# A graph network kernel: first transposes of a dense group one step later, the router's constant by VectorE, 256 columns sorted early, tables of 136, 476 and 170 columns

## The chip, the cores and the metric

The kernel runs on one core of a Trainium2 chip. The metric is the device time of one launch in microseconds (us), as the median of a few runs. The core has five instruction streams that work side by side and meet at semaphores: TensorE (PE, with its weight loads shown apart as PEld), VectorE (DVE), ScalarE (ACT), GpSimd (POOL) and SyncE (SP). DVEq, ACTq, POOLq and SPq are their sequencers, where waits and DMA issues show.

## The reference, cut to what matters

```python
# x: 6250 nodes x 256; src, dst: 100000 edges; edge_attr: 100000 x 64
x = x + gnn0(layernorm(x), edge_attr)      # sums of edge_attr by src (graph 0), mean, then two matmuls (512 hidden)
x = x + ffn0(layernorm(x))                 # 8 experts, all of them for every node:
#   w = softmax(feat @ Wr + br)            #   the router: 256 -> 8, br is its constant
#   h = relu(bn(feat @ W1 + b1)); h = relu(bn(h @ W2 + b2)); y = h @ Wo + bo    # 256 -> 256 -> 256 -> 256 per expert
#   sum over experts of w * y
x = x + gnn1(layernorm(x), edge_weight)    # octonion product, then a weighted sum of support[src] by dst (graph 1)
x = x + ffn1(layernorm(x))                 # graph attention over 131072 random edges of 8192 rows (graph 2) gives scores,
#                                          # top 2 of 4 experts, each 256 -> 512 -> 256 with gelu
```

The three graphs are edge lists in any order. Where a sum by node is wanted, the edges are first put in order by blocks of 128 nodes ("buckets"), so that a sum becomes a product with a one-hot matrix on TensorE.

## The kernel before

**Tables.** At the start VectorE and ScalarE work out for every edge the place to which its record goes. Edges lie as 128 partitions by columns: 782 columns for graphs 0 and 1, 1024 for graph 2. A table takes 50 passes over its columns, one a bucket: a distance and a mask on ScalarE (line 1667 among them), a running count (scan, line 1008) and a predicated copy (line 1015) on VectorE, besides an earlier pass that counts the buckets. Graph 0's table is made in three parts of `PARTS` columns (line 112: 4, 13 and 6 times 34, so 136, 442 and 204), since its first scatters may start as soon as the first part is out. Each part has its own region of `part_chunks` chunks of records in memory: 192, 512 and 256, 960 together.

**Scatters on GpSimd.** One column of 128 records is one indirect DMA that GpSimd issues (line 832), about 1.3 us apart. It scatters graph 0's 782 columns, then graph 1's 782, then those of graph 2 that are not sorted otherwise. Then it waits for the normed tokens of the dense stage and gathers rows of these for graph 1 (line 856, 832 gathers, each from `xl` by the records in `mring`), scatters 160 late columns of graph 2 and gathers for graph 2 (line 868).

**Sort.** Some columns of graph 2 take no scatter: TensorE puts them in order by products of one-hot matrices. `SORTED, SORTED_LATER = 6, 6` (line 116) counts blocks of 32 columns: 192 early (`SORT_A`) and 192 later, between the products of the octonion stage. For each column VectorE makes two one-hot matrices (lines 1119 and 1120), ScalarE scales two (lines 1713, 1714) and TensorE adds six products into the banks (line 1901). `ITERS[2] -= SORTED + SORTED_LATER` (line 139) takes these columns off graph 2's scatters; its last 5 x 32 are the late ones. `KEPT` is the number of columns that are left to the scatters.

**Sums of graph 0.** When its records lie in order, they are loaded in sets of 8 chunks; VectorE makes rests and one-hots (lines 1187, 1188, 1191), TensorE adds three products a chunk into banks 1 to 7 (lines 1934 to 1936), once over the chunks of parts 0 and 1 and once over those of part 2. Ahead of each, `sum_records0` clears the banks (line 1923).

**Dense stage.** The 6250 nodes are 13 groups of 4 tiles of 128. One turn of a loop of 12 finishes a group and begins the next: a front ahead of the loop does the first part of group 0, a back behind it the rest of the last. An order written out by hand (`order`, line 575) is walked by TensorE, VectorE and ScalarE alike, each doing its share of every step:

- `first`, `second`, `third` e: the three products of expert e. `first` and `second` write hidden banks 4 and 5 by turns (line 1965), and ScalarE takes each result away (line 1744 for the experts). `third` writes banks 6 and 7 (line 1979), half of a group's tiles in each, and VectorE adds each bank, times the gate, to the nodes (line 1255). Each new writer of a bank waits until its reader is through with the last content.
- `turn1`: transposes of the next group's normed nodes (line 1948) and of its edge means (line 1990); `mlp1` and `mlp2`: the two products of the first graph network for that group; `turn2`: transposes again, for the experts.
- `logits`: the router. TensorE multiplies by `wr` (line 2011) and adds the constant `brr`, held in one partition, by a product with a row of ones (line 2012); VectorE takes the maximum from the bank, subtracts it, and after ScalarE's exponential scales by the sum (lines 1292 to 1300). TensorE's next router waits for the gates of this one.
- `hand`: a copy of the transposed nodes for the experts' `first`.

Ahead of `turn1` in VectorE's queue stand, in every turn of the loop: the norm of the next group, an add of a constant to its nodes, and its edge means. VectorE's adds for `third` 0 of the group in hand stand behind these and ahead of `turn1`'s copies. The names of the trace are the memory regions of the program: `rD` holds the normed and transposed nodes, `rB` weights, edge means and `brr`, `rS` and `rH` hidden values, `rX` the nodes.

At the end of each group VectorE norms its nodes once more and ScalarE's queue stores them to `xl` (line 1768), 14 stores in all. GpSimd's first gather waits for the last of them.

Of the kernel before, what the change touches and what calls it, by code (L numbers as in the profile page):

```python
# [23 lines left out]
ALU = mybir.AluOpType  # L24
# [5 lines left out]
P = 128  # L30
# [49 lines left out]
def build(nc, t, out):  # L80
# [10 lines left out]
    TG = 4  # L91
# [20 lines left out]
    PARTS = [c * 2 * g0.stage for c in (4, 13, 6)]  # L112
# [3 lines left out]
    SORTED, SORTED_LATER = 6, 6  # L116
# [28 lines left out]
    with ctx:  # L145
# [86 lines left out]
        brr = rB.take(NX, rows=1)  # L232
# [164 lines left out]
        def upper(a, w):  # L397
# [12 lines left out]
                   (brr, row(t["L0_ffn_br"])), (wr, by_k(t["L0_ffn_Wr"])), (wg[:], by_k(t["L1_ffn_W_gat"]))]  # L410
# [164 lines left out]
        order = [("second", 0), ("first", 1), ("third", 0), ("second", 1), ("turn1", 0), ("first", 2), ("third", 1), ("mlp1", 0),  # L575
# [296 lines left out]
        def _(v):  # L872
# [358 lines left out]
            def dense(part, f, g, hid, y):  # L1231
# [42 lines left out]
                for kind, e in steps(part):  # L1274
# [13 lines left out]
                    if kind == "logits":  # L1288

                        v.wait_ge(s_lg, past(f, 1, 1))  # L1290
                        lg = bank[3][:, 0:TG * NX].rearrange("p (t e) -> p t e", e=NX)
                        d.add(v.tensor_reduce(gmx[:], lg, AX, ALU.max))
                        own()
                        v.tensor_tensor(gate_next[:], lg, gmx[:].unsqueeze(2).broadcast_to([P, TG, NX]), ALU.subtract).then_inc(s_sh, 1)
                        v.wait_ge(s_ex, past(f, 1, 1))
                        d.add(v.tensor_reduce(gsm[:], gate_next[:], AX, ALU.add))
                        own()
                        d.add(v.reciprocal(gsm[:], gsm[:]))
                        own()
                        v.tensor_tensor(gate_next[:], gate_next[:], gsm[:].unsqueeze(2).broadcast_to([P, TG, NX]), ALU.mult).then_inc(s_gt, 1)  # L1300
# [18 lines left out]
            def dense_counted(part, f, g, hid, y):  # L1319
                if part == "both":  # L1320
                    d.enter(f[0], 3 * NORM + 1 + 2 + TG + 3 + 1 + NX * TG)
                if part == "back":
                    d.leave(GROUPS - 1)
                dense(part, f, g, hid, y)
# [544 lines left out]
        def _(pe):  # L1869
# [85 lines left out]
            def dense(part, f, g, hid, y):  # L1955
# [27 lines left out]
                for kind, e in steps(part):  # L1983
# [20 lines left out]
                    if kind == "logits":  # L2004
# [4 lines left out]
                        for j in range(TG):  # L2009
                            for k in range(KD):  # L2010
                                pe.matmul(bank[3][:, j * NX:(j + 1) * NX], xT[:, k, cols(j)], wr[:, k, :], start=(k == 0), stop=False)
                            mm = pe.matmul(bank[3][:, j * NX:(j + 1) * NX], ones[0:1, :], brr, start=False, stop=True)
# [196 lines left out]
```

## Time and profile before

| | us |
|---|---|
| median of 3 runs | 5526.48 (5523.81 to 5533.49) |
| the profiled execution: its time | 5524.31 |
| the profiled execution: its span | 5522.5 |
| busy: PE | 3939.2 (71%) |
| busy: PEld | 2638.9 (48%) |
| busy: DVE | 3221.0 (58%) |
| busy: ACT | 1707.5 (31%) |
| busy: POOL | 3993.5 (72%) |

The profile shows one execution. A line L1255 is line 1255 of the kernel before. A duration in a row of the timeline is that of a run of equal instructions (x4 is four of them); the bracket behind it is the engine's idle time ahead of it and what ended this. The granted clock of TensorE is given in parts of its full 2.4 GHz: 1.00 is 2.4, 0.50 is 1.2 GHz.

### The profile page before, as it was taken

How to read it: one execution, taken by the hardware profiler on the slowest of the kernel's cores; microseconds unless marked ns; L12 is line 12 of the kernel's file. 1: busy time of each engine (PE TensorE's matmuls, PEld its weight loads, DVE VectorE, ACT ScalarE, POOL GpSimd, SP SyncE). 2: the span in 40 equal slices, each digit the busy share in tenths (PEclk: the TensorE clock that was granted, in tenths of full speed). 3: DMA queues.
4: the chain of work that ended last, by engine and by line, in shares of the span. 5: the costliest groups of instructions: out<-in, count | busy, mean ns of one | idle time of the engine just before them, and what ended most of it. 6: DMA issues, size and time to landing. Idle time of an engine off the chain costs nothing.

```text
span 5522.5 us, 87430 instructions
## 1 busy us (share of the span) xinstructions
PE 3939.2 (71%) x21816; PEld 2638.9 (48%) x21817; DVE 3221.0 (58%) x8881; ACT 1707.5 (31%) x2980; POOL 3993.5 (72%) x4121
## 2 busy tenths in 40 slices
PE   0000096559999999999867667665778988888884
PEld 0000044545555555555555555554555555565553
DVE  7789878973443444434466666665654444444446
ACT  4886471002222222222211111110333434434332
POOL 1777777777777777777777777776777777777771
PEclk9999996559999999999978888886779898999896
DMA  8222435730000000000033333335011111111116
GB/s 293 52 54 53 114 59 120 178 108 7 7 11 7 7 7 6 8 8 6 10 116 102 102 103 103 102 101 126 2 18 32 28 30 30 28 32 29 31 30 248
DMA packets 498274, 346.31 MB, mean 63 GB/s; under 512 B 369871, under 2 KB 417500, under 8 KB 495740
## 3 DMA queue, kind: packets, MB, share of 16 engines
q0 software_dynamic: 144768, 148.57, 12.8%
q1 hardware_dynamic: 303416, 114.45, 8.2%
q10 hardware_dynamic: 49988, 82.30, 4.7%
q14 instruction: 84, 0.69, 0.0%
q8 instruction: 18, 0.29, 0.0%
HBM read 234.63 MB, written 109.57 MB: 62 GB/s over the span
## 4 chain that ended last, share of the span: by engine, by line
POOL 50%; issue 22%; DMA 11%; PE 8%; DVE 5%; SPq 3%; ACT 1%; POOLq 0%; DVEq 0%; ACTq 0%
POOL rec L832 34%; POOL rD L868 10%; POOL rH L856 7%; PE psum L2048 4%; DMA rH<-xl,mring 3%; DMA rD<-rA 3%; DMA rD<-gat,mring 2%; PE psum L2122 2%; DMA rec<-rD,iring 2%; SPq L648 1%; PE psum L1901 1%; DMA mring<-rec 1%; PE psum L2158 0%; DVE rD L887 0%; DVE rD L889 0%
## 5 line engine op out<-in xcount | busy, mean ns | idle before, releaser
L832 POOL DMA_INDIRECT rec<-pring,iring x1422 | 1397.3, 983 | 439.1 <-issue 439.1
L868 POOL DMA_INDIRECT rD<-gat,mring x1072 | 1018.5, 950 | 348.3 <-issue 336.4
L832 POOL DMA_INDIRECT rec<-rD,iring x782 | 775.2, 991 | 343.7 <-issue 237.2
L856 POOL DMA_INDIRECT rH<-xl,mring x832 | 799.8, 961 | 290.3 <-issue 248.7
L2048 PE MATMUL psum<-rO,rH 128*128 128x128 f32 x3328 | 543.9, 332 | 338.5 <-DMA rH<-xl,mring 274.8
L2048 PEld LDWEIGHTS psum<-rO,rH 128*128 128x128 f32 x3328 | 504.4, 240 | 382.9 <-issue 253.0
L1744 ACT ACTIVATE rH<-psum,bnf 128x512 f32<-128x512 f32 x416 | 323.4, 777 | 810.0 <-PE psum L1965 810.0
L1357 DVE TENSOR_TENSOR rB<-rB,psum 128x256 f32 x832 | 350.0, 421 | 355.0 <-PE psum L2048 238.6
L1255 DVE SCALAR_TENSOR_TENSOR rX<-psum,gate,rX 128x256 f32 (+1 forms) x416 | 181.1, 479 | 602.2 <-issue 522.4
L2122 PE MATMUL psum<-rB,rS 128*128 x832 | 475.6, 712 | 4.3 <-issue 4.3
L2130 PE MATMUL psum<-rS,rH 128*128 128x256 f32 x1664 | 414.9, 406 | 3.0 <-DVE ham L1492 3.0
L1965 PE MATMUL psum<-rH,rB 128*128 128x512 f32 x832 | 396.2, 621 | 0.9 <-ACT rH L1744 0.9
L1965 PE MATMUL psum<-rS,rB 128*128 128x512 f32 x832 | 383.9, 605 | 2.0 <-DVE rS L1308 2.0
L1979 PE MATMUL psum<-rB,rH 128*128 128x256 f32 x1664 | 376.2, 379 | 0.9 <-ACT rH L1744 0.9
L2130 PEld LDWEIGHTS psum<-rS,rH 128*128 128x128 f32 x1664 | 330.7, 203 | 58.8 <-issue 6.2
L1979 PEld LDWEIGHTS psum<-rB,rH 128*128 128x128 f32 x1664 | 316.1, 190 | 88.6 <-issue 49.3
L1713 ACT ACTIVATE rS<-rS 128x128 f16<-128x128 f16 x192 | 75.7, 395 | 891.0 <-DVE rS L1119 890.8
L1008 DVE TENSOR_TENSOR_SCAN psum<-rX,rE,psum 128x136 f32<-128x136 f32 (+4 forms) x250 | 318.8, 1290 | 46.5 <-ACT rX L1673 37.6
L1873 PE MATMUL psum<-ones,rE 128*50 128x1 f32 x10 | 1.6, 230 | 450.5 <-DVEq L882 450.5
L1510 DVE TENSOR_REDUCE rD<-psum 128x64 f32<-128x192 f32 x134 | 47.7, 356 | 445.5 <-DMA rD<-gat,mring 272.7
L2158 PE MATMUL psum<-rD,rO 128*128 128x20 bf16 x3216 | 141.5, 176 | 172.5 <-DVEq L882 172.0
L1934 PE MATMUL psum<-rS,rO 128*128 128x66 bf16 x960 | 161.8, 240 | 132.2 <-DVE rO L1191 127.8
(317 smaller groups left out, 7127.8 us busy)
## 6 DMA issues: line engine op xcount, KB each, us to landing
rec<-rB SPq DMA_DIRECT2D x60, 528.0 KB, 14.7
rS<-rec ACTq DMA_DIRECT2D x120, 264.0 KB, 2.8
rD<-in_edge_attr SPq DMA_DIRECT2D x45, 544.0 KB
rec<-pring,iring POOLq DMA_INDIRECT x1422
rD<-gat,mring POOLq DMA_INDIRECT x1072
rB<-experts_out SPq DMA_DIRECT2D x7, 2048.0 KB, 11.5
rH<-xl,mring POOLq DMA_INDIRECT x832
experts_out<-ham ACTq DMA_DIRECT2D x52, 256.0 KB
```

The source lines that it names most:

```text
L832: pool.indirect_dma_start(into, bass.IndirectOffsetOnAxis(ap=iring[:, s, c:c + 1], axis=0), record, None).then_inc(s_sc[s], 16)
L856: pool.indirect_dma_start(rows1[:, s * SC + c, :], None, xl_d[:], bass.IndirectOffsetOnAxis(ap=mring[:, s, c * R1:c * R1 + 1], axis=0)).th ...
L868: pool.indirect_dma_start(r2[:, s, c * GW:(c + 1) * GW], None, gat_d[:], bass.IndirectOffsetOnAxis(ap=mring[:, s, c * R2:c * R2 + 1], axis ...
L1008: v.tensor_tensor_scan(cums[j % 3][:, 0:T], masks[j][:, a:z], zeros[:, 0:T], start, ALU.add, ALU.add).then_inc(s_scan, 1)
L1255: ins = v.scalar_tensor_tensor(out=x_, in0=bank[6 + b][:, j * D:(j + 1) * D], scalar=gate[:, 2 * b + j, e:e + 1], in1=x_, op0=ALU.mult, op ...
L1357: d.add(v.tensor_tensor(a, a, sums_, ALU.add))
L1744: a.activation(into, bank[4 + hidden % 2], func, bias=bias, scale=scale).then_inc(s_hr, 1)
L1965: mm = pe.matmul(bank[4 + hidden % 2], w_, x_, start=(n == 0), stop=(n == len(products) - 1))
L1979: mm = pe.matmul(bank[6 + b][:, j * D:(j + 1) * D], x_, w_, start=(n == 0), stop=(n == len(ps) - 1))
L2048: mm = pe.matmul(bank[4 + p_ % 4][:, at:at + P], rows1[:, s * SC + c, k * P:(k + 1) * P], oh[:, s * SC + c, :], start=True, stop=True)
L2122: mm = pe.matmul(bank[3 + u % 2], FW1[:, e, k, m * P:(m + 1) * P], big[:, k, bass.ds(past(g, W, 0), W)], start=(k == 0), stop=(k == KD - 1))
L2130: mm = pe.matmul(bank[5][:, j * D:(j + 1) * D], HB[:, (e % 2) * KF + k, (2 * m + j) * P:(2 * m + j + 1) * P], FW2[:, e, k, :], start=(k == ...
```

## The change

Four edits. The tables of graph 0 get 136, 476 and 170 columns; the first part stays, the chunks become 192, 544 and 224 (960 as before). 256 columns of graph 2 are sorted early in place of 192, and so many fewer are scattered: its scatters ahead of the gathers are 416 in place of 480, with the 160 late ones as they were. The router's constant is loaded into all partitions and added by VectorE. In the hand-written order `first` 2 stands ahead of `turn1`.

```diff
-    PARTS = [c * 2 * g0.stage for c in (4, 13, 6)]
+    PARTS = [c * 2 * g0.stage for c in (4, 14, 5)]
...
-    SORTED, SORTED_LATER = 6, 6
+    SORTED, SORTED_LATER = 8, 6
...
-        brr = rB.take(NX, rows=1)
+        brr = rB.take(NX)
...
-                   (brr, row(t["L0_ffn_br"])), (wr, by_k(t["L0_ffn_Wr"])), (wg[:], by_k(t["L1_ffn_W_gat"]))]
+                   (brr, row(t["L0_ffn_br"]).broadcast_to([P, NX])), (wr, by_k(t["L0_ffn_Wr"])), (wg[:], by_k(t["L1_ffn_W_gat"]))]
...
-        order = [("second", 0), ("first", 1), ("third", 0), ("second", 1), ("turn1", 0), ("first", 2), ("third", 1), ("mlp1", 0),
+        order = [("second", 0), ("first", 1), ("third", 0), ("second", 1), ("first", 2), ("turn1", 0), ("third", 1), ("mlp1", 0),
...
-                        d.add(v.tensor_reduce(gmx[:], lg, AX, ALU.max))
+                        d.add(v.tensor_tensor(gate_next[:], lg, brr.unsqueeze(1).broadcast_to([P, TG, NX]), ALU.add))
                         own()
-                        v.tensor_tensor(gate_next[:], lg, gmx[:].unsqueeze(2).broadcast_to([P, TG, NX]), ALU.subtract).then_inc(s_sh, 1)
+                        d.add(v.tensor_reduce(gmx[:], gate_next[:], AX, ALU.max))
+                        own()
+                        v.tensor_tensor(gate_next[:], gate_next[:], gmx[:].unsqueeze(2).broadcast_to([P, TG, NX]), ALU.subtract).then_inc(s_sh, 1)
...
-                    d.enter(f[0], 3 * NORM + 1 + 2 + TG + 3 + 1 + NX * TG)
+                    d.enter(f[0], 3 * NORM + 1 + 2 + TG + 4 + 1 + NX * TG)
...
                         for j in range(TG):
                             for k in range(KD):
-                                pe.matmul(bank[3][:, j * NX:(j + 1) * NX], xT[:, k, cols(j)], wr[:, k, :], start=(k == 0), stop=False)
-                            mm = pe.matmul(bank[3][:, j * NX:(j + 1) * NX], ones[0:1, :], brr, start=False, stop=True)
+                                mm = pe.matmul(bank[3][:, j * NX:(j + 1) * NX], xT[:, k, cols(j)], wr[:, k, :], start=(k == 0), stop=(k == KD - 1))
                         mm.then_inc(s_lg, 1)
```

The added lines move the numbers behind them by two: line 1965 is 1967 after the change, 1979 is 1981.

On TensorE, the body of the dense loop around `turn1` read so before the change, from the last products ahead of `turn1`, the whole of `second` 1, to the first half of `third` 1 (each row is a run of like instructions of the program; a product of 4-byte values is one instruction here and two records in the profile):

```order
L1965 MATMUL psum<-rH,rB 128x512 x4
L1985 ISA
L1948 MATMUL psum<-ident,rD 128x128 x8
L1987 REGISTER_ALU
L1990 MATMUL psum<-ident,rB 64x128 x4
L1963 REGISTER_ALU
L1965 MATMUL psum<-rS,rB 128x512 x2
L1963 REGISTER_ALU
L1965 MATMUL psum<-rS,rB 128x512 x2
L1975 REGISTER_ALU
L1979 MATMUL psum<-rB,rH 128x256 x4
```

and reads so after it:

```order
L1967 MATMUL psum<-rH,rB 128x512 x4
L1965 REGISTER_ALU
L1967 MATMUL psum<-rS,rB 128x512 x2
L1965 REGISTER_ALU
L1967 MATMUL psum<-rS,rB 128x512 x2
L1987 ISA
L1950 MATMUL psum<-ident,rD 128x128 x8
L1989 REGISTER_ALU
L1992 MATMUL psum<-ident,rB 64x128 x4
L1977 REGISTER_ALU
L1981 MATMUL psum<-rB,rH 128x256 x4
```

The two pairs of products from `rS` are `first` 2. They stood between the transposes and the first half of `third` 1 and now stand ahead of the transposes, so that nothing is left between the transposes of the edge means and `third` 1.

At the router TensorE had, before the change, from the last product of `third` 4 to the first of `second` 5:

```order
L1979 MATMUL psum<-rB,rH 128x256 x4
L2011 MATMUL psum<-rB,rD 128x8 x2
L2012 MATMUL psum<-rB,ones 128x8
L2011 MATMUL psum<-rB,rD 128x8 x2
L2012 MATMUL psum<-rB,ones 128x8
L2011 MATMUL psum<-rB,rD 128x8 x2
L2012 MATMUL psum<-rB,ones 128x8
L2011 MATMUL psum<-rB,rD 128x8 x2
L2012 MATMUL psum<-rB,ones 128x8
L2021 REGISTER_ALU
L1963 REGISTER_ALU
L1965 MATMUL psum<-rH,rB 128x512 x4
```

and has after it:

```order
L1981 MATMUL psum<-rB,rH 128x256 x4
L2013 MATMUL psum<-rB,rD 128x8 x8
L2022 REGISTER_ALU
L1965 REGISTER_ALU
L1967 MATMUL psum<-rH,rB 128x512 x4
```

Four products with the row of ones are gone; the eight with `wr` stand as one run. On VectorE the same router, in the loop, was:

```order
L1292 TENSOR_REDUCE gmx<-psum 128x4 [waits router_logits]
L877 REGISTER_ALU
L1294 TENSOR_TENSOR gate_next<-psum,gmx 128x32 [waits dve_own]
L1296 TENSOR_REDUCE gsm<-gate_next 128x4 [waits router_exp]
```

and is:

```order
L1292 TENSOR_TENSOR gate_next<-psum,rB 128x32 [waits router_logits]
L877 REGISTER_ALU
L1294 TENSOR_REDUCE gmx<-gate_next 128x4 [waits dve_own]
L877 REGISTER_ALU
L1296 TENSOR_TENSOR gate_next<-gate_next,gmx 128x32 [waits dve_own]
L1298 TENSOR_REDUCE gsm<-gate_next 128x4 [waits router_exp]
```

One add of 128x32, with the wait for the engine's own result behind it, stands between TensorE's router and the maximum.

## Rows read from the trace of the kernel before

**Rows 1.** The page's chain of work that ended last, its shares by engine.
```profile
POOL 50%; issue 22%; DMA 11%; PE 8%; DVE 5%; SPq 3%; ACT 1%; POOLq 0%; DVEq 0%; ACTq 0%
```

**Rows 2.** Timeline, all engines: start, us, instruction, [idle before <-what ended it].
```profile
2755.00 0.39 ACTq L1768 DMA_DIRECT2D xl<-rS  x1
...
2762.28 0.98 POOL L856 DMA_INDIRECT rH<-xl,mring  x1 [4.98 <-DMA mring<-rec]
```

**Rows 3.** The page's DMA issues: count, KB each, median us to landing.
```profile
xl<-rS ACTq DMA_DIRECT2D x14, 512.0 KB, 2.9
```

**Rows 4.** Instructions by line, GpSimd, 1300 to 2700: busy, mean ns, idle before.
```profile
L832 POOL DMA_INDIRECT rec<-pring,iring x1083 | 1067.6, 986 | 334.4 <-issue 334.4
```

**Rows 5.** Timeline of VectorE, the early sort; 187 columns lie between the two.
```profile
689.23 0.25 DVE L1119 TENSOR_SCALAR rX<-rX 128x128 f16<-128x128 f16 x1 [13.73 <-PE psum L1901]
...
860.64 0.25 DVE L1119 TENSOR_SCALAR rX<-rX 128x128 f16<-128x128 f16 x1 [0.25 <-PE psum L1901]
```

**Rows 6.** By line and shape, VectorE and ScalarE, 0 to 900: tables of graph 0.
```profile
L1008 DVE TENSOR_TENSOR_SCAN psum<-rX,rE,psum 128x442 f32<-128x442 f32 x50 | 55.7, 1132 | 3.3 <-ACT rX L1673 2.4 <-DVE rH L994 0.6 <-DVE rX L1015 0.3
L1015 DVE COPY_PREDICATED rX<-rX,psum 128x442 f32<-128x442 int32 x50 | 32.6, 653 | 1.5 <-DVE rX L1015 1.5
L1008 DVE TENSOR_TENSOR_SCAN psum<-rX,rE,psum 128x204 f32<-128x204 f32 x50 | 32.0, 644 | 31.7 <-ACT rX L1673 30.9 <-DVE rH L994 0.6 <-DVE rX L1015 0.3
L1015 DVE COPY_PREDICATED rX<-rX,psum 128x204 f32<-128x204 int32 x50 | 19.1, 381 | 1.5 <-DVE rX L1015 1.5
...
L1667 ACT ACTIVATE rB<-rB,iota 128x442 f32<-128x442 f32 x50 | 32.1, 661 | 44.8 <-DVEq L882 39.7
L1667 ACT ACTIVATE rB<-rB,iota 128x204 f32<-128x204 f32 x50 | 22.1, 461 | 16.6 <-DVEq L882 11.5
```

**Rows 7.** Timeline of VectorE, sums of graph 0, start of the second part.
```profile
1130.07 0.69 DVE L1187 TENSOR_TENSOR rS<-rS 128x512 f32<-128x512 f32 x1 [4.35 <-DMA rS<-rec]
```

**Rows 8.** Timeline of TensorE at the same place.
```profile
1125.83 8.49 PE L1923 MATMUL psum<-rS 128*128 128x512 f32 x14 [4.16 <-DVEq L882]
```

**Rows 9.** Timeline of TensorE: router and what follows; first row behind another group's.
```profile
1472.76 3.70 PE L1965 MATMUL psum<-rH,rB 128*128 128x512 f32 x8
...
2051.02 0.51 PE L2011 MATMUL psum<-rB,rD 128*128 128x8 f32 x4
2051.46 0.38 PE L2012 MATMUL psum<-rB,ones 1*128 1x8 f32 x2
...
2054.34 5.40 PE L1965 MATMUL psum<-rH,rB 128*128 128x512 f32 x8
2059.57 3.60 PE L1965 MATMUL psum<-rS,rB 128*128 128x512 f32 x8
```

**Rows 10.** Stretches of TensorE: busy (rows), granted clock (PEclk), DMA share, GB/s.
```profile
1988.00:1991.50 3.50, 1.83 (x8) 0.50 0.02 1
2044.00:2051.00 7.00, 7.00 (x27) 1.00 0.06 6
2055.50:2058.50 3.00, 3.00 (x4) 0.50 0.02 1
```

**Rows 11.** Timeline of TensorE around turn1, in four groups of the dense stage.
```profile
1406.81 1.97 PE L1948 MATMUL psum<-ident,rD 128*128 128x128 f32 x8 [4.78 <-DVEq L882]
...
1641.51 1.97 PE L1948 MATMUL psum<-ident,rD 128*128 128x128 f32 x8 [4.69 <-DVEq L882]
...
1989.67 1.97 PE L1948 MATMUL psum<-ident,rD 128*128 128x128 f32 x8 [4.69 <-DVEq L882]
1992.31 1.03 PE L1990 MATMUL psum<-ident,rB 128*64 128x128 f32 x4 [0.67 <-DVEq L882]
...
1996.96 3.62 PE L1979 MATMUL psum<-rB,rH 128*128 128x256 f32 x16
...
2569.89 1.97 PE L1948 MATMUL psum<-ident,rD 128*128 128x128 f32 x8 [4.68 <-DVEq L882]
```

**Rows 12.** Timeline of VectorE: its adds for the expert step third 0.
```profile
1994.36 1.66 DVE L1255 SCALAR_TENSOR_TENSOR rX<-psum,gate,rX 128x256 f32 x4
```

## The prediction

> **What bounds the kernel now.** I read the chain of work that ended last first: half of the span is GpSimd (POOL), issuing one indirect DMA after another, "issue" gaps another 22% [rows 1]. A reader would conclude that fewer scatters shorten the kernel. That has to be tested where GpSimd hands over. Everything that the change touches lies ahead of the gathers of line 856, and these wait for two things: GpSimd's own early scatters and the last store of the dense stage's tokens. The all-engine timeline of that place shows both arriving together [rows 2]. The first gather begins at 2762.28 after 4.98 us of idle, so the last scatter ended at 2757.3; the idle itself is a load of records that could only be issued behind the scatters. The last store of normed tokens is issued at 2755.00 and, at a store's median of 2.9 us to landing [rows 3], is in at 2757.9. Two chains end within 1 us of each other, so the time after the change is set by the later one: the scatters, or table phase, early sort, sums of graph 0 and dense stage (the **compute chain**). Each edit must be booked on its chain; what shortens one alone brings nothing.
>
> **The scatter chain.** Between 1300 and 2700 us there are 1083 scatters, 986 ns busy and 334.4/1083 = 309 ns of gap each, 1.295 us together [rows 4]. 64 columns more in the sort are 64 scatters fewer ahead of the hand-over: 82.9 us, so GpSimd is through near 2674. The tables' new sizes leave it alone: 782 scatters of graph 0 as before, and the middle table, needed when the first 136 columns are out, is ready long before that in either version.
>
> **The compute chain, delays.** (a) *Sort.* In its steady part every column takes the same: from the one-hot at 689.23 to that at 860.64 there are 187 columns, 171.41/187 = 0.917 us [rows 5]. 64 x 0.917 = 58.7 us. All that follows (parameters, octonion table, sums) stands behind it in VectorE's queue, so all of it is on the chain. (b) *Tables of 476 and 170 columns instead of 442 and 204.* From the two sizes shown a scan costs (1132 - 644)/238 = 2.05 ns a column and a predicated copy (653 - 381)/238 = 1.14 ns [rows 6]. The middle table is bound by VectorE (3.3 us of idle before all its scans): 34 x 3.19 ns x 50 = +5.4 us. Counting its buckets is one more pass of 50 and has no row here; priced like the copy, the nearest, it is 34 x 1.1 ns x 50 = +1.9 us. The last table waits for ScalarE (31.7 us of idle before its scans), whose distance costs (661 - 461)/238 = 0.84 ns a column; distance and mask together give back 34 x 1.68 ns x 50 = 2.9 us. One-row steps of 544 instead of 512 chunks add under 1 us. The tables cost +5.2 us (bounds: 2.5 if the count were free, 8 if ScalarE gave nothing back). (c) *Sums of graph 0.* The chunks stay 960 (192 + 544 + 224). Between the two parts VectorE waits 4.35 us for a load that had to follow GpSimd's last scatter of graph 0 [rows 7]; with the later sort these scatters are long done and the wait goes. It brings nothing: over the same time, 1125.83 to 1134.3, TensorE clears the banks [rows 8], and the third set of one-hots needs buffers that it empties behind that. What is late next is the clearing. So the dense stage starts 58.7 + 5.2 = **63.9 us later**, and that has no cover: between sort and dense stage nothing waits for anything outside this chain but for that load.
>
> **What the dense stage gives back.** (d) *Router.* From its first product at 2051.02 to the next big one at 2054.34 it takes 3.32 us. Without line 2012's products the four groups of line 2011 follow each other at the first one's pace, 0.44 us, or at most 0.54 [rows 9]: 1.8 to 2.2, say 1.9, so 1.4 us saved. Then the products behind it take 5.40 us where the next, just like them, take 3.60 [rows 9]: the granted clock is 0.50 (1.2 GHz) from 2055.5 to 2058.5, and 1.00 ahead of the router [rows 10]. The group at 1472.76 follows the same router and takes 3.70, so the fall does not always come even now; with 1.9 us of tiny products instead of 3.3 I take it as gone, 1.8 us. Bounds 1.4 and 3.2; I take 3.2, in 13 groups. VectorE's added add (128x32) is one small operation of some 0.2 us, by my estimate from the shape that the reduce beside it has, and hidden: VectorE then idles for the next third step. Only the front, which hands on through it, pays. (e) *Transposes one step later.* The intent is plain: TensorE stands 4.69 us before the transposes and 0.67 us before those of the edge means [rows 11], both for VectorE, and "first 2" could run there. But look who is late next. "third 1" writes the bank that VectorE frees with its adds of "third 0". These four run from 1994.36 for 1.66 us, after norm, constant and edge means [rows 12]; the first bank is free halfway, near 1995.3. The new order is: first 2 (3.60 us, as the like steps of rows 9) from 1984.98 to 1988.6, wait, transposes at 1989.67, wait, edge means at 1992.31, wait to 1995.3, third 1, which now begins at 1996.96 [rows 11]. That is 1.6 us gained, not 4.7. And TensorE has under 2 us of work between 1988.6 and 1995.3. In the present order the granted clock is 0.50 from 1988 to 1991.5, after 3 us of that stall [rows 10]. Bounds for third 1: no loss, or all of its 3.62 us at half clock, +3.6. The nearest row is the 1.8 us behind the router; I take 1.5. The move saves 0.1 us a group (bounds -2.0 and +1.6).
>
> The ordinary group lasts (2569.89 - 1641.51)/8 = 116.05 us [rows 11]; new, 112.7. Ten groups from 1406.81 on: 33 us, and 2.6 that the two before 1641.51 have above 116.05. The first and the last turn of the loop give 3.2 each for the router, the front 1.5 (its router runs at half clock, the added add counts): **44 us** given back. The dense stage ends 63.9 - 44 = 20 us later, the scatters 83 us earlier.
>
> A rule of the Trainium skill speaks against the move. The page "TensorE: Matmul & The Clock Gate", section "Part 4: PE-mode transpose", says that transposes do not count as busy for the clock as products do. By that, transposes between two waits leave third 1 at half clock for longer, up to the bound above, and the sum would be some 20 us higher. The rows here show it only weakly: with transposes amid products, 2044 to 2051 has clock 1.00.
>
> **Behind the hand-over.** GpSimd now waits for the store with its records long loaded, so the first gather follows the landing at once, where now it is 2762.28 against 2757.9: 4.4 us. A little is lost again, as the convolution's first one-hots keep their distance from the dense end: 4 us (bounds 0 and 4.4). Behind that nothing changes: as many gathers, late scatters, products.
>
> **Sum.** 63.9 - 44 - 4 = +16 us on the profiled execution's 5524.3: 5540. The median of the runs shown is 2.2 us above it: 5542; I give 5541.
>
> **Rivals.** *A, the forecast*: the compute chain decides, 5541. *B*: the clock stays up in the rearranged stretch; each group saves 1.6 us more, 12 x 1.6 = 19: 5522. For it: one long wait becomes three. Against: the fall within 3 us of the present stall. *C, worse still*: half clock stays behind the router (12 x 1.8 = 22) or covers all of third 1 (12 x 2 = 24): 5563. It decides if the granted clock is still 0.50 behind the shortened router, or through third 1. For it speaks that the present router has the fall in nearly every group, against it the one at 1472.76. *D*: the move brings what the stall shows, 4.69 + 0.67 us and half of the transposes' 1.97 us, 6.3 us in each of 12 groups, 76 in all: 5541 - 76 = 5465. Against it stand VectorE's adds of third 0. *E, the change doesn't do what it says on this chain*: somewhere in the 1200 us ahead of the dense stage is slack that I read as work, and the longer sort costs nothing: 5541 - 59 = 5482. *F* would be the scatter chain deciding after all; it would need 100 us off the compute chain, and D is not enough for it.
>
> **Chances.** 0.2% (11 us) is about what a measurement of this kernel can tell from no change, which puts the line for slower at 5537.5. A 0.57 (5533 to 5549), B 0.15, C 0.13, D 0.07, E 0.08. Slower: three quarters of A, and C, 0.56. Same: the rest of A, and B, 0.29. Faster: D and E, 0.15. The range leaves out D, E and an edge of C: 5518 to 5566.
>
> **What would show it.** In the new profile: the first transposes of the dense stage some 64 us later; groups 112.7 us apart; 3.6 us for the products behind the router; TensorE waiting 2 to 3 us ahead of third 1, released by VectorE's add; GpSimd idle for about 100 us ahead of its first gather. Groups of 109 us would mean that (e) was read wrong, of 114 and more that the clock was. If GpSimd does not stand before that gather, the booking on two chains is wrong altogether.

## The result and the profile after

| | before | changed |
|---|---|---|
| median of 7 runs, us | 5527.67 (5523.81 to 5533.49) | 5545.86 (5542.02 to 5549.66) |
| span of the profiled execution | 5522.5 | 5541.9 |
| ratio | 1 | 1.0031 (95% interval 1.0021 to 1.0042) |

The change costs 18 us. The sum had said +16 (5541), the likeliest case 5533 to 5549. First the place where it is decided, where both chains met before [rows 2]. The chain of work that ended last, by engine, on the page of the changed kernel:

```profile
PE 34%; issue 20%; POOL 19%; DVE 15%; DMA 6%; ACT 3%; DVEq 1%; ACTq 1%; POOLq 0%; SPq 0%
```

Against [rows 1] GpSimd fell from 50% to 19% and TensorE rose from 8% to 34%: the walk back no longer leaves the dense stage for the scatters. The timelines of GpSimd and of ScalarE's queue at the hand-over:

```profile
2680.08 0.96 POOL L832 DMA_INDIRECT rec<-pring,iring  x1 [0.30 <-issue]
2786.72 0.98 POOL L856 DMA_INDIRECT rH<-xl,mring  x1 [105.68 <-issue]
```
```profile
2782.68 0.39 ACTq L1770 DMA_DIRECT2D xl<-rS  x1
```

GpSimd is through with the scatters at 2681 (forecast: about 2674) and stands 105.68 us; the profile calls this "issue", but the last token store, issued at 2782.68, is what it waits for: in all ten kernels of this study whose GpSimd stands idle there, the first gather begins 4.03 to 4.04 us behind that issue. From that issue to the first gather it is 4.04 us now and was 7.28 [rows 2]: the 3.2 us that the loads of records had cost. The first gather is 24.4 us later than before; the sum had 16 for it.

The compute chain, stage by stage (us; times from the source line's first and last rows):

| | before | changed | difference |
|---|---|---|---|
| last copy of the tables begins | 659.7 | 665.9 | +6.2 (1.4 of it from a later first copy) |
| early sort on TensorE, first to last product | 176.9 | 235.3 | +58.4 (forecast 58.7) |
| sums of graph 0, first to last product of the first kind | 318.7 | 322.3 | +3.6 (forecast 0) |
| dense stage starts | 1225.6 | 1292.3 | +66.7 (forecast 63.9) |
| dense stage, first transpose to last store | 1529.4 | 1490.4 | -39.0 (forecast -44) |
| first gather | 2762.3 | 2786.7 | +24.4 |
| first to last gather | 1084.2 | 1078.9 | -5.3 |

The first three differences make 68.2 of the 66.7 us; the other -1.5 lies between these stages. The last row is nothing that the change did: over all kernels of this study, whose gathers are the same, that stretch lies anywhere from 1077.7 to 1088.4 us.

The tables, by line and shape (count, busy, mean ns of one, idle before); compare [rows 6]:

```profile
L1008 DVE TENSOR_TENSOR_SCAN psum<-rX,rE,psum 128x476 f32<-128x476 f32 x50 | 59.1, 1200 | 3.3 <-DVE rX L1015 2.7 <-DVE rH L994 0.6
L1015 DVE COPY_PREDICATED rX<-rX,psum 128x476 f32<-128x476 int32 x50 | 34.4, 687 | 1.5 <-DVE rX L1015 1.5
L957 DVE TENSOR_SCALAR_CACHE_REDUCE rX<-rB,iota 128x476 f32<-128x476 f32 x50 | 31.5, 705 | 0.5 <-DVE rX L1037 0.5
```

Scan and copy grew as priced (1200 against 1132 + 34 x 2.05 = 1202, 687 against 653 + 34 x 1.14 = 692). The counting pass had a row all along, line 957, which the prediction overlooked; for 442 columns it took 668 ns, so it costs (705 - 668) x 50 = 1.9 us, the 1.9 that had been borrowed from the copy.

Now the dense stage. TensorE at the router of one group:

```profile
2095.46 1.85 PE L2013 MATMUL psum<-rB,rD 128*128 128x8 f32 x16
2097.16 3.68 PE L1967 MATMUL psum<-rH,rB 128*128 128x512 f32 x8
2100.68 3.60 PE L1967 MATMUL psum<-rS,rB 128*128 128x512 f32 x8
```

1.70 us from its first product to the next big one in place of 3.32, and 3.52 for the step behind in place of 5.23 [rows 9]: 3.3 us, where 3.2 had been forecast. The clock does not fall there any more: in all twelve turns router and step take 5.22 us together. VectorE's added add takes 0.19 us. At `turn1`, TensorE and then VectorE:

```profile
2028.41 3.60 PE L1967 MATMUL psum<-rS,rB 128*128 128x512 f32 x8
2033.62 1.09 PE L1950 MATMUL psum<-ident,rD 128*128 128x128 f32 x8 [1.61 <-DVEq L882]
2036.26 0.71 PE L1992 MATMUL psum<-ident,rB 128*64 128x128 f32 x4 [1.55 <-DVEq L882]
2039.23 5.78 PE L1981 MATMUL psum<-rB,rH 128*128 128x256 f32 x16 [2.26 <-DVE rX L1255]
2044.85 1.88 PE L1967 MATMUL psum<-rD,rG 128*128 128x512 f32 x4
```
```profile
2038.31 1.66 DVE L1255 SCALAR_TENSOR_TENSOR rX<-psum,gate,rX 128x256 f32 x4
```

The picture is the one drawn ahead: the one wait of 4.69 us [rows 11] has become three (1.61, 1.55, 2.26), the last ended by VectorE's adds of `third` 0. The step that the clock's fall hits has changed, from `first` 2 to `third` 1, which takes 5.78 us instead of 3.62. Granted clock in three stretches (us, busy (rows), clock, DMA share, GB/s):

```profile
2036.50:2039.00 2.50, 0.47 (x4) 0.52 0.43 132
2039.50:2042.50 3.00, 3.00 (x8) 0.50 0.02 1
2044.00:2050.00 6.00, 6.00 (x16) 1.00 0.02 1
```

And the groups, the transposes at `turn1` eight groups apart:

```profile
1693.35 1.09 PE L1950 MATMUL psum<-ident,rD 128*128 128x128 f32 x8 [1.20 <-DVEq L882]
...
2601.27 1.10 PE L1950 MATMUL psum<-ident,rD 128*128 128x128 f32 x8 [1.72 <-DVEq L882]
```

(2601.27 - 1693.35)/8 = 113.49 us; forecast 112.7, before 116.05. Two things were left to explain: 0.8 us a group, and 3.6 us in the sums, where nothing had been forecast.

### The profile page after: what moved, and what is told of

Its sections match the earlier page's. It is cut to its first block, busy times and chain, and to the rows that moved or that the text cites. A ratio compares the mean times of both kernels' runs of the same rounds, so it can differ in the third digit from the quotient of the medians.

```text
span 5541.9 us, 88772 instructions
## 1 busy us (share of the span) xinstructions
PE 3958.2 (71%) x22098; PEld 2637.7 (48%) x22099; DVE 3277.0 (59%) x9023; ACT 1751.5 (32%) x3108; POOL 3943.1 (71%) x4057
## 4 chain that ended last, share of the span: by engine, by line
PE 34%; issue 20%; POOL 19%; DVE 15%; DMA 6%; ACT 3%; DVEq 1%; ACTq 1%; POOLq 0%; SPq 0%
PE psum L1967 13%; POOL rD L868 10%; PE psum L1981 8%; POOL rH L856 6%; PE psum L1903 5%; PE psum L2049 4%; DMA rH<-xl,mring 3%; POOL rec L832 3%; DMA rD<-gat,mring 2%; DVE rO L1188 2%; PE psum L2123 2%; DVE rX L1015 1%; ACT rB L1660 1%; DVE rS L1187 1%; ACTq L1649 1%
## 5 line engine op out<-in xcount | busy, mean ns | idle before, releaser
L832 POOL DMA_INDIRECT rec<-pring,iring x1358 | 1340.0, 987 | 420.5 <-issue 420.2
L1981 PE MATMUL psum<-rB,rH 128*128 128x256 f32 x1664 | 398.2, 395 | 22.9 <-DVE rX L1255 22.1
L1981 PEld LDWEIGHTS psum<-rB,rH 128*128 128x128 f32 x1664 | 330.4, 199 | 115.3 <-issue 43.5
L1967 PE MATMUL psum<-rH,rB 128*128 128x512 f32 x832 | 376.4, 595 | 0.9 <-ACT rH L1746 0.9
```

The costliest lines, as they stand in the source:

```text
L832: pool.indirect_dma_start(into, bass.IndirectOffsetOnAxis(ap=iring[:, s, c:c + 1], axis=0), record, None).then_inc(s_sc[s], 16)
L1967: mm = pe.matmul(bank[4 + hidden % 2], w_, x_, start=(n == 0), stop=(n == len(products) - 1))
L1981: mm = pe.matmul(bank[6 + b][:, j * D:(j + 1) * D], x_, w_, start=(n == 0), stop=(n == len(ps) - 1))
```

## The experiments

Each ran beside the kernel before. For the dense stage three readings of each trace are compared, since they are much steadier than the time: its length from the first transpose to the last store, the mean of the last ten group lengths (edge-mean transposes to edge-mean transposes), and the time from the start of the step behind `turn1` to the start of the next (3.4 to 3.5 at full clock; where extra products stand there, "full clock" means `third` 1 behind them).

| kernel | router | order | ratio to before (95%) | dense stage | group | step behind turn1 |
|---|---|---|---|---|---|---|
| before | old | old | 1 | 1529.4 | 116.31 | 3.8 to 4.0, two of 5.1 and 5.3 |
| changed | new | new | 1.0031 | 1490.4 | 113.41 | 4.9 to 6.5 |
| e1_order_back | new | old | 1.0050 (1.0036 to 1.0064) | 1492.4 | 113.82 | 3.7 to 5.9 |
| e2_sort_192 | new | new | 0.9992 (0.9983 to 1.0001) | 1489.5 | 113.47 | 5.0 to 6.6 |
| e3_router_alone | new | old | 0.9992 (0.9983 to 1.0001) | 1492.9 | 113.85 | 3.8 to 6.0 |
| e4_tables_back | new | new | 1.0008 (0.9999 to 1.0017) | 1487.0 | 113.07 | 5.0 to 6.5 |
| e5_sort224 | new | old | 0.9961 (0.9948 to 0.9975) | 1494.7 | 113.79 | 3.7 to 6.0 |
| e6_router_back | old | new | 1.0127 (1.0112 to 1.0143) | 1543.1 | 117.70 | 5.2 to 6.0 |
| e7_filler | new | new | 0.9999 (0.9990 to 1.0008) | 1466.8 | 111.24 | full clock |
| e8_fill_early | new | new | 1.0038 (1.0023 to 1.0053) | 1489.2 | 113.26 | 5.0 to 6.6, one of 3.6 |
| e9_fill_late | new | new | 1.0008 (0.9998 to 1.0018) | 1472.9 | 111.79 | full clock |
| x_order8 | new | further | 0.9952 (0.9938 to 0.9965) | 1444.4 | 109.22 | 3.6 or 5.2 |
| v1_x_sort224 | new | further | 0.9912 (0.9899 to 0.9926) | 1444.9 | 109.27 | 3.6 or 5.2 |
| v2_x_fill256 | new | further | 0.9916 (0.9902 to 0.9929) | 1432.1 | 108.07 | full clock |

**e1_order_back.**

```diff
-        order = [("second", 0), ("first", 1), ("third", 0), ("second", 1), ("first", 2), ("turn1", 0), ("third", 1), ("mlp1", 0),
+        order = [("second", 0), ("first", 1), ("third", 0), ("second", 1), ("turn1", 0), ("first", 2), ("third", 1), ("mlp1", 0),
```

> The changed kernel with the old order in the dense loop (turn1 ahead of first 2); sort, tables and router as changed. Read of the changed trace: third 1 takes 5.78 us where the like step takes 3.62, and the group lasts 113.49 us where the router alone should have brought it from 116.05 to 112.7. Theory (the move itself costs about 0.8 us a group, since half clock covers all of third 1): 12 x 0.8 = 10 us less than the changed kernel, 5536, and 5.3 to 5.4 us fewer between the transposes of every eighth group. Rival, the prediction's own term (the move gains 0.1 us a group): 5547, no difference that can be measured.

5554.7 us, ratio 1.0050: not faster but, if anything, slower. The theory read from the changed trace alone falls. With the old order and the new router the groups last 113.82 us, not the 113.0 that the router's 3.3 us would leave of 116.31.

**e2_sort_192.**

```diff
-    SORTED, SORTED_LATER = 8, 6
+    SORTED, SORTED_LATER = 6, 6
```

> The changed kernel with 192 columns sorted early as before, all else as changed. Theory of two chains: the dense stage ends 58 us earlier, near 2724, but the 64 scatters come back, GpSimd is through only at 2757 to 2764 and its first gather begins at 2762 as in the kernel before: 5526, 20 us less than the changed kernel and equal to the kernel before. Rival, one chain (the dense stage alone decides): 5546 - 58 = 5488. Rival, the scatters alone decide: more scatters make it slower than the changed kernel, above 5546.

5525.14 us. Last store and first gather (ScalarE's queue; GpSimd):

```profile
2726.48 0.39 ACTq L1770 DMA_DIRECT2D xl<-rS  x1
```
```profile
2765.53 0.98 POOL L856 DMA_INDIRECT rH<-xl,mring  x1 [5.15 <-DMA mring<-rec]
```

The tokens are there some 36 us before the gather, which waits for its records behind the scatters. The dense stage is 39.9 us shorter than before and none of it arrives at the end: two chains, as forecast.

**e3_router_alone.** The kernel before with the edits of `brr`, of line 2012 and of VectorE's logits only.

> The kernel before with nothing but the router's edit (constant by VectorE). Theory of two chains: the dense stage ends some 13 x 3.3 = 43 us earlier, near 2712, and the first gather stays at 2762 because the scatters end at 2757: same time as before, 5527. Groups 112.7 us apart, 3.6 to 3.7 us for the products behind the router. Rival (the dense stage decides): 5484. Rival (the clock's fall behind the router has another cause than the router's length): groups still 114.5 us apart.

5523.71 us, no difference again. The dense stage is 36.5 us shorter, where 13 x 3.3 = 43 had been expected. TensorE behind the transposes of two neighbouring groups:

```profile
1976.42 1.97 PE L1950 MATMUL psum<-ident,rD 128*128 128x128 f32 x8 [4.65 <-DVEq L882]
1979.12 1.03 PE L1992 MATMUL psum<-ident,rB 128*64 128x128 f32 x4 [0.72 <-DVEq L882]
1979.94 5.01 PE L1967 MATMUL psum<-rS,rB 128*128 128x512 f32 x8
...
2090.12 1.97 PE L1950 MATMUL psum<-ident,rD 128*128 128x128 f32 x8 [4.60 <-DVEq L882]
2092.81 1.03 PE L1992 MATMUL psum<-ident,rB 128*64 128x128 f32 x4 [0.72 <-DVEq L882]
2093.64 6.18 PE L1967 MATMUL psum<-rS,rB 128*128 128x512 f32 x8
```

Before the change the next step began 3.8 to 4.0 us behind the start of `first` 2 in nine of eleven turns, and 5.1 and 5.3 us behind it in the first two. The waits are the same to 0.1 us; with the shorter router the step lasts 5.01 and 6.18 us. So the stretch at half clock behind the wait is not fixed by the wait: from start to start it now wanders from 3.8 to 6.0.

**e4_tables_back.**

```diff
-    PARTS = [c * 2 * g0.stage for c in (4, 14, 5)]
+    PARTS = [c * 2 * g0.stage for c in (4, 13, 6)]
```

> The changed kernel with tables of 136, 442 and 204 columns as before. Theory (the prediction's term): 5.2 us less than the changed kernel, 5541; the last copy of the tables 5 us earlier. The sums of graph 0 took 3.4 us longer in the changed kernel, with 0.2 us more in every loop turn of their first part; if the tables' sizes (23 turns for 22) are the cause, this goes as well and the time is 5537; if it is something else (where the code lies), it stays.

5533.81 us, ratio 1.0008 against 1.0031. The last copy is 4.2 us earlier and the sums are back at 318.9 us. In the first of their two passes, the step from one set's first VectorE instruction to the next is 2.57 us, but in the kernels with the new tables it is 2.77 us once in a loop turn of four sets, as here in the changed kernel:

```profile
983.73 0.68 DVE L1187 TENSOR_TENSOR rS<-rS 128x512 f32<-128x512 f32 x1
...
986.51 0.69 DVE L1187 TENSOR_TENSOR rS<-rS 128x512 f32<-128x512 f32 x1
```

Such steps stand 19 to 22 times in each of the eight kernels with the new tables, and 0 to 2 times in the six with the old ones, whatever else they change. The tables' sizes are the cause, then (23 turns for 22 in that pass, or what depends on it); by what mechanism a turn gets 0.2 us longer is open. The length of the sums alone would not show it: in e3_router_alone, with the old tables, they take 321.5 us, because VectorE waits there 2.58 us for a load of records in place of 1.01 before, and such waits differ from one execution to another.

**e5_sort224.** e3_router_alone with `SORTED` 7.

> The kernel before with the router's edit and 224 columns sorted early (order and tables as before). Theory of two chains: against the run with the router's edit alone, whose last token store was issued at 2726.7 and whose first gather began at 2762.2, the compute chain grows by 32 x 0.917 = 29 us (store at 2756, landed at 2759) and the scatters end 41 us earlier, near 2717: first gather at 2760, so 5522 to 5526, no faster than the router alone. The chains cross between 192 and 224 columns. Rival (GpSimd's work decides, fewer scatters are fewer microseconds): 5524 - 41 = 5483.

5515.31 us, 8 us less than e3_router_alone where next to none was expected. Store at 2753.8, first gather at 2757.9 behind 39.99 us of idle: the compute chain decides. The first gather is 4.3 us earlier than in e3_router_alone, since the record loads are no longer last; the rest of the 8 us is not explained, and the two profiled executions are equally long (5515.8 and 5516.0 us). The crossing lies between 192 and 224 columns, as told.

**e6_router_back.** The changed kernel with the constant added by TensorE again.

> The changed kernel with the router as before (TensorE adds the constant); order, sort and tables as changed. Measures what the router gives in the new order. Theory from the group lengths so far (113.5 us changed, 113.8 with the router alone, 116.05 before): router and move are not additive, since the stretch at half clock behind the transposes grew from 3.8 to 4.7 us a step when the router got shorter. If the router is worth its own 3.3 us here too, the time is 5546 + 13 x 3.3 = 5589; if it is worth the 2.3 us a group that it brought in the old order, 5576.

5606.43 us, and the dense stage 52.7 us longer than in the changed kernel: more than either expectation. TensorE at a router of it, and at one of the kernel before:

```profile
2127.03 0.51 PE L2011 MATMUL psum<-rB,rD 128*128 128x8 f32 x4
...
2130.66 6.68 PE L1965 MATMUL psum<-rH,rB 128*128 128x512 f32 x8
2137.18 3.60 PE L1965 MATMUL psum<-rS,rB 128*128 128x512 f32 x8
```
```profile
1585.26 0.51 PE L2011 MATMUL psum<-rB,rD 128*128 128x8 f32 x4
...
1589.20 6.34 PE L1965 MATMUL psum<-rH,rB 128*128 128x512 f32 x8
1595.38 3.60 PE L1965 MATMUL psum<-rS,rB 128*128 128x512 f32 x8
```

Router and the step behind it cost 2137.18 - 2127.03 = 10.15 us in the first. The old router has three prices in either kernel, with the same instructions, and what differs is how often each comes: before, 8.55 us in ten of twelve turns, 6.85 and, in the turn shown, 10.12 once each; here 8.5 in four, 6.85 in two and 10.1 in six. Over the last ten turns of the four kernels in which order and router are crossed (means, us, from start to start):

| kernel | router | order | group | router and step behind | step behind turn1 | all the rest |
|---|---|---|---|---|---|---|
| before | old | old | 116.31 | 8.54 | 4.13 | 103.64 |
| e3_router_alone | new | old | 113.85 | 5.22 | 4.91 | 103.72 |
| e6_router_back | old | new | 117.70 | 8.99 | 5.63 | 103.08 |
| changed | new | new | 113.41 | 5.22 | 5.48 | 102.71 |

With the old router the move alone lengthens the group by 1.4 us; with the new one it shortens it by 0.4. All the rest of the group depends on the order alone to within 0.4 us. So 1.4 of the 1.8 us by which the two edits fail to add up lie in the two stretches where the clock falls; why it falls in one turn and not in the next is open.

**e7_filler.** Four products of 128x512 that change nothing, in the three waits.

```diff
+                def fill(part, f, n):
+                    if part == "both":
+                        pe.wait_ge(s_gt, past(f, 1, 0) + FREE)
+                        for _ in range(n):
+                            pe.matmul(bank[3], EW1[:, 2, 0, cols(0)], xTb[:, 0, :], start=True, stop=True)
...
                     if kind == "turn1":
+                        fill(part, f, 1)
                         pe.wait_ge(s_xln, past(f, 2, 1))
                         turn(xln, bank[0:2]).then_inc(s_tr, 1)
+                        fill(part, f, 1)
                         pe.wait_ge(s_at, past(f, 1, 1))
...
                         mm.then_inc(s_atr, 1)
+                        fill(part, f, 2)
```

> The changed kernel with four extra products of 128x512 in the dense loop, written to a bank that nobody reads before the router overwrites it: one ahead of turn1's transposes, one between them and those of the edge means, two ahead of third 1. They lie in TensorE's waits of 1.6, 1.55 and 2.2 us and change no result. Theory (the waits let the granted clock fall, and third 1 pays for it): the clock stays at 1.00, third 1 takes 3.6 us in place of 5.1 to 6.5, and 12 x 1.9 = 23 us go: 5523. Rival (the transposes themselves or the long activity before bring the fall): third 1 stays above 5 us, and the products, twice as long at half clock, cost up to 1 us a group: 5546 to 5558.

The same place of the timeline, and its clock:

```profile
2025.76 1.09 PE L1950 MATMUL psum<-ident,rD 128*128 128x128 f32 x8 [0.36 <-DVEq L882]
2026.69 1.02 PE L1975 MATMUL psum<-rS,rB 128*128 128x512 f32 x2
2028.45 0.60 PE L2000 MATMUL psum<-ident,rB 128*64 128x128 f32 x4 [0.73 <-DVEq L882]
2028.88 1.88 PE L1975 MATMUL psum<-rS,rB 128*128 128x512 f32 x4
2031.42 3.72 PE L1987 MATMUL psum<-rB,rH 128*128 128x256 f32 x16 [0.66 <-DVE rX L1255]
```
```profile
2027.00:2031.00 4.00, 3.03 (x10) 1.00 0.47 141
2031.50:2034.50 3.00, 3.00 (x14) 1.00 0.02 1
```

`third` 1 takes 3.72 us, the clock is 1.00 throughout, the group lasts 111.24 us with a spread of 0.5 and the dense stage is 23.6 us shorter. The run's median is 5532.9, 13 us under the changed kernel where 23 had been expected; the profiled execution, 5522.6, is the fastest of its runs. `third` 1 begins 10.3 to 10.8 us behind `second` 1's end, as in the changed kernel (10.3 to 10.9), so the gain is in the clock behind the waits and not in their sum. Useless work makes the kernel faster. The transposes are still among the products, and the clock stands.

**e8_fill_early and e9_fill_late.** The first has only the products ahead of the two groups of transposes, the second only the two ahead of `third` 1.

> The changed kernel with extra products only in the first two waits (one ahead of turn1's transposes, one ahead of those of the edge means), none ahead of third 1, where 2.2 us of wait stay. If the clock falls for the whole row of waits together, two products are enough and third 1 takes 3.6 us (groups 111.3 apart, 5523). If the last wait alone is what brings it down, third 1 stays at 5 us or more (groups near 113.4, 5546).

> The changed kernel with extra products only ahead of third 1 (two), none in the first two waits of 1.6 and 1.55 us with the transposes between. If the transposes and the waits around them bring the clock down, the two products themselves run at half clock, take up to 3.4 us and third 1 begins later and partly slow: groups at 113 or more. If the last wait is the cause, third 1 takes 3.6 us and groups are 111.3 apart.

Measured: 5554.27 and 5537.95 us, groups of 113.26 and 111.79 us. The first time is 8 us above the changed kernel's, though the dense stage is no longer; in the profiled executions the sums and the gathers, which the edit leaves alone, took 3 and 9 us more.

First e8_fill_early, then e9_fill_late:

```profile
2038.06 0.60 PE L2000 MATMUL psum<-ident,rB 128*64 128x128 f32 x4 [0.69 <-DVEq L882]
2041.03 5.29 PE L1987 MATMUL psum<-rB,rH 128*128 128x256 f32 x16 [2.38 <-DVE rX L1255]
```
```profile
2033.01 1.04 PE L1998 MATMUL psum<-ident,rB 128*64 128x128 f32 x4 [1.60 <-DVEq L882]
2033.84 3.07 PE L1975 MATMUL psum<-rS,rB 128*128 128x512 f32 x4
2036.75 3.62 PE L1987 MATMUL psum<-rB,rH 128*128 128x256 f32 x16
```

In the first the clock is up at the edge means (0.60 us for the four transposes) and falls for `third` 1 after one wait of 2.38 us, in ten turns of eleven. In the second it is down already there (1.04 us) in this turn and four others, after waits of 1.2 and 1.6 us; the two products then run partly at half clock (3.07 us for 1.88), end about when the bank comes free, and `third` 1 has full clock again. In the other turns the clock stays up over waits of the same length, 1.2 to 1.7 and 1.6 us. So both rivals had a part: either set of waits can bring the clock down, and work put into the last wait takes the slow stretch upon itself at little cost (111.79 us a group).

**x_order8.** `first` 2 and `first` 3 both ahead of `turn1`; every later `first` moves up by one.

```diff
+        order = [("second", 0), ("first", 1), ("third", 0), ("second", 1), ("first", 2), ("first", 3), ("turn1", 0), ("third", 1), ("mlp1", 0),
+                 ("second", 2), ("first", 4), ("third", 2), ("second", 3), ("mlp2", 0), ("third", 3), ("second", 4), ("first", 5),
+                 ("turn2", 0), ("third", 4), ("second", 5), ("first", 6), ("logits", 0), ("third", 5),
+                 ("second", 6), ("first", 7), ("third", 6), ("hand", 0), ("second", 7), ("first", 0), ("third", 7)]
```

> The changed kernel with every first product one step earlier from first 3 on, so that first 2 and first 3 both stand ahead of turn1, and mlp2 and the router between second and third steps. Theory (VectorE's adds of third 0, not TensorE's work, set the start of third 1): third 1 begins as far behind second 1 as now, 10.6 us, but one step more, 3.44 us, is done by then: 12 x 3.4 = 41 us less, and up to 64 if the clock stays up as well; GpSimd is through with its scatters at 2681 and does not hold it up: 5482 to 5505. Rival (the hidden step's place elsewhere falls empty, TensorE waits there for ScalarE): no gain, 5546 or more.

5507.91 us. TensorE:

```profile
2020.42 1.04 PE L1950 MATMUL psum<-ident,rD 128*128 128x128 f32 x8
2021.29 0.60 PE L1992 MATMUL psum<-ident,rB 128*64 128x128 f32 x4
2024.23 3.72 PE L1981 MATMUL psum<-rB,rH 128*128 128x256 f32 x16 [2.34 <-DVE rX L1255]
```

Both waits for the norm and the edge means are gone, the one for VectorE's adds stays (2.34 us), and the group lasts 109.22 us, 4.2 less; the dense stage is 46.0 us shorter. The time is 3 us above the upper end of what was expected, which had the changed kernel's 5546 as its base, while the sums took another 2.7 us more in this execution (325.0): VectorE waits there 2.59 us for one load of records, where the changed kernel's two waits are 0.22 and 0.57. In this group the clock held over the wait ahead of `third` 1; in eight of eleven turns it does not.

**v1_x_sort224, v2_x_fill256.** The same order with the old tables; the first with `SORTED` 7, the second with 8 and the two products ahead of `third` 1.

> The kernel with first 2 and first 3 ahead of turn1 (x_order8), but 224 columns sorted early and the old tables: a version meant to beat both. Theory of two chains: its last store moves from 2743.3 to about 2743.3 - 29.3 - 4 to 7 (tables and sums) = 2708, the scatters end 41 us later, 2681 + 41 = 2722 with 5 us of record loads behind them, first gather near 2727 in place of 2747.4: 5508 - 20 = 5488. If the dense stage alone decided, 5473; if only GpSimd's work counted, 5508 + 41 = 5549.

> The same order with 256 columns sorted early, the old tables and two extra products in the wait ahead of third 1. In x_order8 third 1 began with half clock in two groups of three (5.24 us against 3.56 to the next step). Theory: with the clock up in all, about 8 x 1.7 = 13 us less, the tables 4 to 7 less: store at 2743 - 19 = 2724, first gather at 2728, 5508 - 19 = 5489, the same as with 224 columns from the other side. Rival (two products are not enough behind transposes): no change of the group's 109.2 us and 5502.

5480.98 and 5483.10 us, 7 and 6 us under what was expected. The first gather of each, in this order:

```profile
2721.50 0.98 POOL L856 DMA_INDIRECT rH<-xl,mring  x1 [4.97 <-DMA mring<-rec]
```
```profile
2725.38 0.98 POOL L856 DMA_INDIRECT rH<-xl,mring  x1 [52.26 <-issue]
```

The first is held by the scatters (its last store was issued at 2703.8), the second by the dense stage, after 52 us of GpSimd idle: the same time from the two sides of the crossing. v1_x_sort224 is the version that beats both kernels, by 0.9% (0.9912, interval 0.9899 to 0.9926), some 50 us under the kernel before. With it the scatters decide.

## Why the prediction was right, and where it was not

**Two chains, the later decides.** Right, and shown from both sides: 36.5 and 39.9 us off the dense stage bring nothing while GpSimd's scatters end at 2757 to 2760 (e3_router_alone, e2_sort_192), and 64 scatters fewer only leave GpSimd idle when the last store is issued at 2783.

**Delays (a) and (b).** The sort cost 58.4 for 58.7 us, the tables 4.8 within themselves for 5.2. **(c)** said that the sums would take the same: they took 3.6 us more. The argument for the gap between the parts held (from the end of the first part to the end of the second it is 92.7 us before and 92.6 in e4_tables_back, with the load's wait gone: the clearing is next). The error lies in taking a loop turn's price as given when its number changes; 0.2 us more in some 20 turns. The first pass grew by 14.1 us, and only 10.3 of them are its one turn more.

**(d) Router, 3.2 us a group.** At its own place it measures 3.3. As a part of a sum it is not a constant: in the old order it brings 36.5 us, because the step behind `turn1` grows from 4.13 to 4.91, in the new one 52.7, where 41 to 43 had been reckoned.

**(e) The move, "saves 0.1 us a group".** This is the step that failed. Its mechanism, that VectorE's adds of `third` 0 are late next, was right: `third` 1 begins 10.65 us behind `second` 1's end where it began at 11.98, a gain of 1.3 for the 1.6 reckoned. Its clock term was too small: 1.5 us taken, 2.2 measured in the group shown and 2.0 in the mean (5.48 against 3.46 at full clock). And the term was meant to hold by itself; alone, with the old router, the move makes the group 1.4 us longer (e6_router_back), inside the bounds given. With the new router it gives 0.4, since the old order's own slow stretch has grown meanwhile (e1_order_back, e3_router_alone). The three kernels with old order and new router agree on 113.8 us, the three with both new, and none of the extra products, on 113.1 to 113.5.

So the sum, -44, met -39 with one term too small and two that depend on each other.

**How much of the hit is luck.** The forecast had the first gather 16 us later; it came 24.4 later: 2.8 us more of delays, 5.0 less from the dense stage, 0.8 less behind the hand-over. In the profiled executions 5.3 us of this came back in the gathers, which the change leaves alone. The 18 us of the medians are nearer to the forecast than the account of them is.

**The rule of the Trainium skill** that was weighed against the move, that transposes do not count as busy for the clock as products do ("TensorE: Matmul & The Clock Gate", "Part 4: PE-mode transpose" of the Trainium skill), is neither shown nor refuted: in e7_filler the clock stays at 1.00 across them, with products on both sides and waits up to 0.73 us in the group shown, and in e9_fill_late it is down after them in five turns of eleven and up in six, with waits of 1.2 us and more on both sides of them.

**Behind the hand-over** 4 us were reckoned and 3.2 measured. **Rivals**: B (the clock holds) and D (the whole stall is won) fell with the 5.78 us of `third` 1; C in part, since half clock does cover much of `third` 1 (2.2 us of the possible 3.6 in the group shown, 1.5 to 3.0 over the turns), but not the step behind the router; E with the sort's full price, F with GpSimd's 105.68 us of idle.

## What to carry to other kernels

Where two chains meet, measure both ends at the meeting point before shortening either, and move work from one to the other until they arrive together: here, with the shorter dense stage, 224 columns beat 192. In this loop the waits of 1.2 to 4.8 us on TensorE cost their length and often the slow clock of the step behind them, and that second price moved when only the router changed, so edits that touch the clock should be tried together and not added up. If a wait cannot be removed, real work from a later step is the best filler (x_order8, 4.2 us a group), but even products that nobody reads can pay (e7_filler, 2.2 us).

## What was not expected of the hardware

- The same wait (4.6 us, then 0.7) is followed by a step of 3.8 to 4.0 us in most turns of one kernel and of 3.8 to 6.0 in another that differs only at the router, some 50 us away in the loop; the same router with its following step takes 6.85, 8.55 or 10.15 us.
- Four products of 0.86 us each without use shorten a group of 113.4 us to 111.2.
- A loop on VectorE with the same body takes 0.2 us more in nearly every turn when the tables' sizes change; why is open.
- 832 gathers that nothing in these kernels changes take from 1077.7 to 1088.4 us, a spread of more than half of what this change costs.
